# Router product on four column groups of TensorE, one-hot rows by one broadcast comparison, expert loads spread over two steps

## What was changed

The router's product changes sides. Before, each tile of 128 tokens was the held weight and the router's 8 columns were streamed past it. Now the router weight, padded with zeros to 32 columns, is held on the four column groups of 32, and 32-token pieces are streamed: one product of 256 columns for each group gives 8 tiles. The logits come out turned, so VectorE turns 32 x 32 blocks back and then adds the bias. The nine calls become four, with other places in the program, and the warm products of the opening are placed otherwise. The 32 one-hot rows are made by four comparisons of 128 x 1024 with both operands broadcast, instead of 32 of 128 x 128. The eight expert loads go from step 0 and the first half of step 1 to steps 0 and 1, two stores of normalised rows one to three groups later, and the constant rows of the experts from groups 4 and 5 of step 1 to groups 1 and 2 of step 2.

```diff
@@ -102,30 +102,33 @@
 TURN_AT = {PLACES[4 * q - 2]: q for q in range(2, QUADS)} | {ROWS_PLACE: 0, divmod(TURNS[4] - 1, NG): 1}
 FETCH_AT = {divmod(ROWS_TURN - 4 + t, NG): (t,) for t in range(12)}
 FETCH_AT |= {divmod(TURNS[4 * (t // 4) - 2] - (7, 6, 4, 3)[t % 4], NG): (t,) for t in range(12, SLOT_TILES)}
-EXPERT_AT = {(0, g): g for g in range(NG)} | {(1, 1): 6, (1, 2): 7}
-KEEP_ROWS_AT = {(0, 1): 0, (0, 2): 1, (0, 4): 2, (1, 2): 3}
+EXPERT_AT = {(0, 1): 0, (0, 3): 1, (0, 5): 2, (1, 0): 3, (1, 1): 4, (1, 3): 5, (1, 4): 6, (1, 5): 7}
+KEEP_ROWS_AT = {(0, 2): 0, (0, 4): 1, (1, 2): 2, (2, 0): 3}
 K_ON_ACT = 2
-CROW_AT = (1, 4)
-CROW_SPREAD_AT = (1, 5)
+CROW_AT = (2, 1)
+CROW_SPREAD_AT = (2, 2)
 FIRST_WEIGHTS_AT = (3, 0)
 
 
 XT_AT = {(0, g): (g + 3,) for g in range(2, 6)}
-LOGITS_AT = {divmod(g + 1, NG): ms for (_, g), ms in XT_AT.items()}
+ROUTE_SEQS = 4
+ROUTE_TILES = ROUTE_SEQS * T // P
+ROUTES = NB // ROUTE_SEQS
+LOGITS_AT = {divmod(4, NG): (2,), divmod(6, NG): (3,)}
 CHOOSE_AT, COUNT_AT, RANK_AT, SLOTS_AT = (1, 0), (1, 1), (1, 2), (1, 3)
 TILE_HOT_AT = (1, 4)
 ROW_HOT_AT = {(1, 5): 0, (2, 0): 1, (2, 1): 2, (2, 2): 3}
 IDS_AT, TILE_EXPERTS_AT = (2, 3), (2, 4)
 PROJECT_FIRST = {6: 2, 8: 3}
 TURN_FIRST = {(0, 4): 2, (0, 7): 3, (0, 9): 4}
-LOGITS_FIRST = {(0, 3): 0, (0, 5): 1, (0, 7): 2, (0, 9): 3, (1, 0): 4}
+LOGITS_FIRST = {(0, 7): 0, (1, 0): 1}
 MOMENTS_FIRST = {(0, 3): (16,), (0, 4): (17,), (0, 5): (18,), (0, 6): (19, 20), (0, 7): (21,), (0, 8): (22, 23), (0, 9): (24, 25), (0, 10): (26, 27),
                  (1, 0): (28, 29), (1, 1): (30,), (1, 2): (31,)}
 STATISTICS_FIRST = 3
 MAX_FIRST = (1, 2)
 WARM_SCORES = {(1, 9): 1, (2, 7): 2}
 WARM_TURN = {(0, 9): 1}
-WARM_FIRST = [(0, u) for u in (0, 1, 2, 9, 10)] + [(1, u) for u in range(NU)]
+WARM_FIRST = [(0, u) for u in (0, 1, 2, 3, 5, 9, 10)] + [(1, u) for u in range(NU)]
 
 
 
@@ -165,7 +168,7 @@
                 if i + 2 < NB:
                     vec.append(("max", i + 2, u))
             act += [("xT", m) for m in XT_AT.get((i, g), ())]
-            vec += [("logits", m) for m in LOGITS_AT.get((i, g), ())]
+            vec += [("logits", r) for r in LOGITS_AT.get((i, g), ())]
             if i + AHEAD < NB and g == PROJECT:
                 vec.append(("qk", i + AHEAD))
             if i + 1 < NB and g == TURN_MAX:
@@ -245,10 +248,10 @@
         later_b = cb[:, 2 * BLK + 2 * P:2 * BLK + 2 * P + 2 * (NT + 1) * E].rearrange("p (h c) -> p h c", h=2)
         iota_row = cb[:, 2 * BLK + 2 * P + 2 * (NT + 1) * E + 2:]
         one_b = cb[:, 2 * BLK + 2 * P + 2 * (NT + 1) * E:2 * BLK + 2 * P + 2 * (NT + 1) * E + 1]
-        dense = sb("dense", [P, 4 * P + E])
+        dense = sb("dense", [P, 4 * P + 32])
         w_raw = dense[:, 0:3 * P].rearrange("p (n d) -> p n d", n=3)
         wp_sb = dense[:, 3 * P:4 * P]
-        wr_sb = dense[:, 4 * P:4 * P + E]
+        wr_sb = dense[:, 4 * P:4 * P + 32]
         w_eff = sb("w_eff", [P, 2, P])
         w_v = sb("w_v", [P, 2, BLK])
         hT = sb("hT", [P, 2, NC_H, P])
@@ -275,6 +278,7 @@
 
 
         logits = sb("logits", [P, NT, E])
+        logits_turned = sb("logits_turned", [P, ROUTE_TILES, 32])
         onehot_b = sb("onehot_b", [P, NT, E], BF16)
         tile_counts = sb("tile_counts", [P, 2, P], BF16)
         r32 = sb("r32", [P, 6, NT])
@@ -322,7 +326,7 @@
 
 
         names = """x_in0 x_in1 x_in2 x_in3 x_in4 dense_in ident_in constants_in masks_in later_in br_in b1_in b1_pad b1_spread nmax_r2 zero_src lora_ps w_eff_done experts_in
-            var_done std_done nmr_done dve_seq xn_vec xn_pool xn_act lg_done part1_done part2_done part3_done
+            var_done std_done nmr_done dve_seq xn_vec xn_pool xn_act logits_turned_done part1_done part2_done part3_done
             q1_out0 q1_out1 q1_out2 q1_out3 q2_out0 q2_out1 q2_out2 q2_out3 q3_out0 q3_out1 q3_out2 q3_out3 nmax_zero max_zeroed0 max_zeroed1
             const_rows0 const_rows1 const_rows2 vd_zero vd_one onehot_done slots_done tile_place_done tile_hot_done row_hot_done rows_done tokens_done rows_kept tile_expert_done
             max_in0 max_in1 nmax1 nmax_r nmax2 nmax3
@@ -873,16 +877,17 @@
             m3 = [rt[:, c, :].rearrange("p (n e) -> p n e", e=E) for c in range(3)]
             iota3 = iota8.unsqueeze(1).to_broadcast(shape)
 
-            def keep_logits(m):
-
-                b0, b1 = XT[m]
-                tiles = slice(2 * b0, 2 * b1)
-                bank, emptied = wait_vec_full(dve, "logits", m)
-                if m == 0:
+            def keep_logits(r):
+
+                tiles = slice(ROUTE_TILES * r, ROUTE_TILES * (r + 1))
+                bank, emptied = wait_vec_full(dve, "logits", r)
+                dve.transpose(logits_turned[:, :, :].rearrange("p n e -> p (n e)"), bank[:, 0:ROUTE_TILES * 32]).then_inc(emptied, 1)
+                wait_vec_emptied(dve, "logits", r)
+                if r == 0:
                     dve.wait_ge(S["br_in"], 16)
                     dve.wait_ge(S["constants_in"], 16)
-                dve.tensor_tensor(logits[:, tiles, :], bank[:, 0:2 * (b1 - b0) * E].rearrange("p (n e) -> p n e", e=E),
-                                  br_sb[:, :].unsqueeze(1).to_broadcast([P, 2 * (b1 - b0), E]), ALU.add).then_inc(emptied, 1)
+                dve.tensor_tensor(logits[:, tiles, :], logits_turned[:, :, 0:E],
+                                  br_sb[:, :].unsqueeze(1).to_broadcast([P, ROUTE_TILES, E]), ALU.add).then_inc(S["logits_turned_done"], 1)
 
             def keep_xT(m):
 
@@ -892,8 +897,7 @@
 
             def choose():
 
-                for m in range(NX):
-                    wait_vec_emptied(dve, "logits", m)
+                dve.wait_ge(S["logits_turned_done"], ROUTES)
                 then(dve.tensor_reduce(r32[:, 0, :], logits[:, :, :], AX.X, ALU.max))
                 then(dve.tensor_tensor(m3[0], logits[:, :, :], r32[:, 0, :].unsqueeze(2).to_broadcast(shape), ALU.is_equal))
                 then(dve.tensor_tensor(m3[0], m3[0], iota3, ALU.mult))
@@ -945,9 +949,9 @@
             def row_onehot(c):
 
                 dve.wait_ge(S["later_in"], 16)
-                for n in range(8 * c, 8 * (c + 1)):
-                    last = dve.tensor_scalar(row_hot[:, n, :], iota_row, r32[:, 5, n:n + 1], None, ALU.is_equal)
-                last.then_inc(S["row_hot_done"], 1)
+                hot = [P, 8, P]
+                dve.tensor_tensor(row_hot[:, 8 * c:8 * (c + 1), :], iota_row.unsqueeze(1).to_broadcast(hot),
+                                  r32[:, 5, 8 * c:8 * (c + 1)].unsqueeze(2).to_broadcast(hot), ALU.is_equal).then_inc(S["row_hot_done"], 1)
 
             def keep_ids():
 
@@ -1058,8 +1062,8 @@
                         max_parts(1, 2 * g + 1)
                     for m in XT_AT.get((i, g), ()):
                         keep_xT(m)
-                    for m in LOGITS_AT.get((i, g), ()):
-                        keep_logits(m)
+                    for r in LOGITS_AT.get((i, g), ()):
+                        keep_logits(r)
                     if (i, g) == CHOOSE_AT:
                         choose()
                     if (i, g) == RANK_AT:
@@ -1162,13 +1166,16 @@
                                          w_v[:, a, :], start=(n == 0), stop=True, skip_group_check=True)
                 last.then_inc(full, 1)
 
-            def route(m):
-                b0, b1 = XT[m]
-                wait_act_emptied(pe, "xT", m)
-                bank, full = begin_vec("logits", m)
-                for n in range(2 * (b1 - b0)):
-                    last = pe.matmul(bank[:, n * E:(n + 1) * E], xnT_all[:, b0 + n // 2, n % 2 * P:(n % 2 + 1) * P], wr_sb,
-                                     start=(n == 0), stop=True, skip_group_check=True)
+            def route(r):
+
+                b0, b1 = ROUTE_SEQS * r, ROUTE_SEQS * (r + 1)
+                for m in sorted({XT_OF[b] for b in range(b0, b1)}):
+                    wait_act_emptied(pe, "xT", m)
+                bank, full = begin_vec("logits", r)
+                tokens = xnT_all[:, b0:b1, :].rearrange("p b t -> p (b t)").rearrange("p (n j t) -> p j n t", j=4, t=32)
+                for j in range(4):
+                    last = pe.matmul(bank[32 * j:32 * j + 32, 0:ROUTE_TILES * 32].rearrange("p (n t) -> p n t", t=32), wr_sb, tokens[:, j],
+                                     start=True, stop=True, skip_group_check=True)
                 last.then_inc(full, 1)
 
             def count_tiles():
@@ -1401,8 +1408,8 @@
                             values(i - steps_ago, burst)
                     for m in XT_AT.get((i, g), ()):
                         turn(m)
-                    for m in LOGITS_AT.get((i, g), ()):
-                        route(m)
+                    for r in LOGITS_AT.get((i, g), ()):
+                        route(r)
                     if i + AHEAD < NB and g == PROJECT:
                         project(i + AHEAD)
                     if i + 1 < NB and g == TURN_MAX:
@@ -1504,7 +1511,7 @@
     arrays = {
         "x": L0_attn_x,
```

(2 more changed lines are left out.)

## The computation

```python
xn = layernorm(x)                                   # x: 16 x 256 x 128
s = attention(xn)                                   # 16 heads of 8, LoRA on q, k, v, alibi, causal
indices = argmax(softmax(xn @ Wr + br))             # one of 8 experts for each token
out = zeros_like(xn)
for i in range(8):
    xi = xn * (indices == i)[..., None]
    out = out + relu(xi @ W1[i] + b1[i]) @ W2[i] + b2[i]
return x + s * silu(out)
```

## The kernel as it stood

| | |
|---|---|
| median of 3 runs | 297.89 us (297.36 to 300.98) |
| profiled execution: time, span | 300.16 us, 298.3 us |
| mean granted clock of TensorE in it | 0.978 |
| PE busy | 276.7 us (93%), 5234 matmuls |
| DVE busy | 225.2 us (75%) |
| ACT busy | 192.3 us (64%) |
| POOL busy | 134.4 us (45%) |

### One profiled run, no edit

One profiled execution on the slowest core, in us unless ns is written; L12 is line 12 of the kernel. 1 busy time (PEld: TensorE's weight loads), 2 busy tenths in 40 slices (PEclk: granted clock), 3 DMA queues, 4 the chain that ended last, 5 costly groups with the idle time before them and its releaser, 6 DMA issues.

```text
span 298.3 us, 12904 instructions
## 1 busy us (share of the span) xinstructions
PE 276.7 (93%) x5234; PEld 213.0 (71%) x5234; DVE 225.2 (75%) x512; ACT 192.3 (64%) x347; POOL 134.4 (45%) x210
## 2 busy tenths in 40 slices
PE   8989999969687999999999999999999999979982
PEld 3557556847465888888788887888888788857651
DVE  4686898699998467685866859586775868676996
ACT  3343246464467768878777877777787776648970
POOL 3171373113136467665756656565766524251000
PEclk9997999999999799999999999999999999999978
DMA  4799579781305133231424224142424313107533
GB/s 134 208 238 214 126 216 280 240 258 32 88 24 131 49 104 86 76 90 49 127 58 113 70 66 104 47 121 58 113 69 85 88 35 95 38 31 210 169 95 105
DMA packets 46810, 33.87 MB, mean 114 GB/s; under 512 B 5048, under 2 KB 44216, under 8 KB 46624
## 3 DMA queue, kind: packets, MB, share of 16 engines
q1 hardware_dynamic: 42520, 26.80, 33.1%
q0 software_dynamic: 2496, 5.12, 6.4%
q10 hardware_dynamic: 1736, 1.14, 1.7%
HBM read 13.17 MB, written 6.75 MB: 67 GB/s over the span
## 4 chain that ended last, share of the span: by engine, by line
PE 69%; DVE 19%; DMA 4%; issue 3%; POOL 1%; ACT 1%; ACTq 1%; SPq 0%; DVEq 0%; POOLq 0%
PE bank L1328 14%; PE bank L1336 12%; PE bank L1241 11%; PE bank L1293 11%; DVE row_max L784 5%; PE bank L1154 4%; PE bank L1249 3%; PE bank L1312 3%; PE bank L1161 3%; DVE w_slots L949 2%; DMA x_all<-x 2%; PE bank L1170 2%; PE bank L1221 2%; PE bank L1320 2%; PE bank L1147 1%
## 5 line engine op out<-in xcount | busy, mean ns | idle before, releaser
L784 DVE TENSOR_REDUCE row_max<-bank 128x2 f32<-128x512 f32 (+3 forms) x176 | 105.1, 625 | 21.8 <-PE bank L1229 19.3
L729 ACT ACTIVATE probs<-bank 128x512 f32<-128x512 f32 (+1 forms) x176 | 89.7, 558 | 45.6 <-PE bank L1249 45.2
L1241 PE MATMUL bank<-qk_stack 64*64 64x64 bf16 (+3 forms) x1024 | 61.1, 237 | 5.4 <-DVE row_max L784 2.5
L1221 PE MATMUL bank<-qk_stack 64*64 64x64 bf16 (+3 forms) x1024 | 61.5, 236 | 0.8 <-DMA qk_stack<-parts 0.6
L528 POOL DMA_INDIRECT expert_rows<-y_slot,token_of x39 | 38.6, 989 | 40.2 <-PE bank L1328 25.7
L514 POOL DMA_INDIRECT xs_slot<-normalised_rows,from_row x39 | 39.6, 1015 | 34.9 <-PE bank L1249 29.0
L1241 PEld LDWEIGHTS bank<-qk_stack 64*64 64x64 bf16 x1024 | 34.5, 108 | 21.7 <-issue 8.5
L711 ACT ACTIVATE w_slots<-w_all 128x1156 f32 x39 | 45.5, 1167 | 2.1 <-issue 1.3
L1293 PE MATMUL bank<-probs,v_diag 128*32 128x64 f32 (+3 forms) x1024 | 46.2, 308 | 0.7 <-DVE o_turned L992 0.5
L1017 DVE TENSOR_TENSOR hT<-bank,w_slots 128x512 f32<-128x512 f32 x39 | 26.9, 691 | 26.0 <-PE bank L1328 25.1
L1328 PE MATMUL bank<-xsT_slot,w_slots 128*128 128x128 f32 x312 | 45.2, 289 | 0.0
(11 more groups left out here) (130 smaller groups left out, 346.3 us busy)
## 6 DMA issues: line engine op xcount, KB each, us to landing
qk_stack<-parts SPq DMA_DIRECT2D x120, 64.0 KB, 2.0
qk_stack<-parts SPq DMA_DIRECT2D x32, 128.0 KB
w_all<-w_experts SPq DMA_DIRECT2D x8, 512.0 KB, 5.4
normalised_rows<-xn_all SPq DMA_DIRECT2D x4, 512.0 KB, 7.0
xn_all<-expert_rows SPq DMA_DIRECT2D x8, 256.0 KB, 4.5
out<-xn_all SPq DMA_DIRECT2D x7, 256.0 KB, 2.3
x_all<-x SPq DMA_DIRECT2D x3, 512.0 KB, 6.2
xs_slot<-normalised_rows,from_row POOLq DMA_INDIRECT x39, 2.8
```

The source lines that it names most:

```text
L729: act.activation(probs[:, m % PROBS, 0:w], bank[:, 0:w], ACT.Exp).then_inc(emptied, 1)
L784: dve.tensor_reduce(row_max[b % 2][:, n, pairs[0]:pairs[-1] + 1], bank[:, 0:ln_u * len(pairs)].rearrange("p (c k) -> p c k", k=ln_u), AX.X ...
L1221: pe.matmul(bank[to, c * ln_u:(c + 1) * ln_u], q[rows, p, n * BLK:(n + 1) * BLK], k[rows, p, 0:(n + 1) * BLK], start=(c == 0), stop=False, ...
L1241: pe.matmul(bank[rows, c * ln_u:(c + 1) * ln_u], k[rows, p, kb * BLK:(kb + 1) * BLK], q[rows, p, kb * BLK:], start=(c == 0), stop=False, s ...
```

## Expected

TensorE's program order was taken to bound the kernel to about 31 us and from 48 to 58, VectorE from 58 to 90, TensorE later; 297.9 - 2.8 - 2.5 = 292.6, put at 293.0 us, between 289.5 and 297.3.

## Timing with the edit

New time over old: 1.0095, so slower.

The changed kernel takes 300.68 us (median of 21 runs, 297.96 to 303.02) against 297.89 us for the kernel before (21 runs, 295.59 to 306.8). The ratio is 1.0095, 95% interval 1.0066 to 1.0124: slower by 2.8 us where 4.9 us less were forecast. The profiled execution of it took 302.9 us (span 301.1 us). The medians in this text take in slow runs too; the ratios leave out those more than 1.5% above the fastest of their kernel, the profiled executions of these two kernels (300.16 and 302.9 us) among them.

A forecast was written before the change was run, and what follows sets the result against it.

The forecast's parts named there:

- Constant rows and transfers, counted as zero: Steps 0 to 2: spreading loads and delaying stores counted as nothing; TensorE takes in the constant rows; rows needed only near 90 us.
- "nearby": One-hot rows: of 2.9 us less only 2.5 counted, since TensorE takes in the constant rows close by.
- The router's 2.8 us: Opening and steps 0 to 2: router products hold 5.6 us of the chain, 2.0 remain; 2.8 us less net.
- 0.5 forecast: Router on TensorE: a new call of eight products takes about 0.5 us with its start, judged from the attention values.
- The one-hot rows' 2.5 us: One-hot rows, 7.5 us of the chain: four comparisons at 1.13 us, 4.5 us together; 2.5 us less counted.
- The way to the other side that the prediction named: Late loads hold constant rows, last store holds first gather, about 5 us each; column groups serial; near 305 us; slower chance 0.05.

## Looking back

### Why the prediction was wrong

The main cause of the slowdown is one that the prediction counted as nothing: the constant rows of the experts were moved out of step 1, into a place in step 2 where TensorE is on the path. With the expert loads and row stores put back and the constant rows left in step 2 the kernel took 301.46 us, ratio 1.0139 to the kernel before (1.0083 to 1.0196); with the constant rows put back too it took 297.01 us, ratio 1.0009 (0.9965 to 1.0052). That is 1.3%, about 4 us, for the place alone (the first of the two over four runs). On the kernel before, the same move costs less: 298.39 us, ratio 1.0045 (1.0022 to 1.0068). Next to the forecast a second term missed by as much: the router's part, put at 2.8 us less, took 2.3 us more when it was run alone.

**Constant rows and transfers, counted as zero: the step that failed.** The prediction counted the move, and the spread transfers with it, as nothing. In step 1 mostly VectorE sets the pace, with the choice, ranks and slots of the tokens: in the kernel before, the constant rows stood nowhere on the chain of waits, and in the changed kernel with them and the transfers put back the 64 products stood on it for 1.88 us and their spread not at all. Moving them made step 1 shorter (17.4 us against 21.6, loads as before in both), but step 2 longer by more (21.6 against 14.4). In the changed kernel TensorE first stood 3.0 us for VectorE, behind the one-hot comparison; then its clock was at 1.2 GHz from 75.0 to 81.9 us, and the projection took 2.08 us and the constant rows 3.57; with their spread, 1.98 us, all of it lay on the chain of waits. The prediction took the TensorE work "nearby" as a reason to take 0.4 us off the one-hot gain; it should have put those products on the path. With twelve products of zeros put into the 3.0 us wait, the profiled execution kept 2.4 GHz there, step 2 took 18.6 us instead of 21.7, and the median went to a ratio of 1.0065 (1.0033 to 1.0096). That this is less than the 1.0095 of the change is likely, but the intervals overlap. The spread transfers as such did no harm that shows: with them in place of the old ones the ratio was 1.0095 instead of 1.0139, and these intervals overlap too.

The Trainium skill, "TensorE: Matmul & The Clock Gate", in its Part 1 on the clock gate, says that the clock follows how busy the engine has been of late; the rows here show the fall behind the idle stretch, and products of zeros in that stretch kept the clock up in that execution. In a kernel without weight loads or row stores between 46 and 52 us the same products kept the clock at 2.4 GHz for the projection (0.86 us) and the constant rows (1.88), but stood 2.70 us on the chain themselves, and nothing was gained: ratio 1.0053 without them, 1.0050 with them.

**The router's 2.8 us: the size of the work was right, what became of it was not.** Eight products of the new form took 0.57 us (0.5 forecast), and TensorE's time for the router fell from 8.2 us to 3.0. But in the opening none of it counted: with either form step 0 began at 40.3 us when the clock did not fall, since VectorE sets the end of that stretch. In step 0 it gave 1.8 us (step 1 began at 51.9 instead of 53.7 us). TensorE then ran out of instructions: with the router's part alone it stood 1.72 us at a pair of mask products, waiting on no semaphore, and went on 1.6 us after a 16 KB transfer of instructions had landed, which had begun late while the queues were full of weights and rows. The choice of the expert began at 56.08 us with the old router and with the new. With no loads or stores of weights and rows issued between 46 and 52 us the stop was gone and the choice began at 54.80 us; in the changed kernel, whose stop was 2.24 us, it began at 57.99. That the stop is the late instructions rests on this and on the times of the transfers: measured from the same instruction of TensorE's program they began 2.2 to 3.7 us later than with the queues nearly empty, and the five stops, 1.2 to 2.8 us, are in the same order. Alone on the kernel before, the router's part cost time: 299.77 us, ratio 1.0077 (1.0034 to 1.0120). The profiled execution of it is level with one of the old router at the choice, and 1.4 us shorter than its own median, so it doesn't show the loss. The cause of that loss is argued and not shown: seven of the eight profiled kernels with the new router had the clock at 1.2 GHz for a part of the stretch from 54 to 65 us, and neither of the two with the old one had; the mean granted clock, median over the runs, was 0.980 with the router's part alone and 0.990 for the kernel before beside it. A mean clock lower by 0.010 is 0.010 x 297 = 3.0 us of work left undone at full speed, an estimate for a path that TensorE sets throughout, and near the 2.3 us measured (0.0077 x 297.3). That less TensorE work brings the lower clock was not tested by itself.

**The one-hot rows' 2.5 us: mis-sized.** The prediction took 1.13 us for each of the four broadcast comparisons that replace the 32 small ones. With loads, stores and constant rows put back they took, on the chain, 2.68, 1.13, 1.13 and 1.79 us, 6.73 in all, against 2.80, 1.30, 1.30 and 1.90, 7.30 in all, for the old form in the same kernel otherwise: 0.6 us less. So the size of the work was right, and the first and the last are the miss: both began while a product of GpSimd ran, and both ended 1.08 us after it. In the changed kernel the first took 2.98 us (another of them 1.21) beside GpSimd's product of the tile numbers, from 71.89 to 74.23 us; the old form's first comparison stood behind the same product, 1.85 us where the others took 0.24. The prediction took all of the 2.92 us as work of the form and did not ask what the first eight waited for. The Trainium skill, "SBUF — State Buffer", section "SBUF: two separate sides", says that a VectorE operation with two SBUF inputs and a GpSimd operation that reads SBUF hold one port pair in turn, each for its whole instruction; the times of the new form agree. In the runs the one-hot part is worth more than its rows show, 1.0077 (1.0034 to 1.0120) without it and 1.0009 (0.9965 to 1.0052) with it, but these intervals overlap; where the rest comes from, if it is real, is open.

**The way to the other side that the prediction named did not happen.** The constant rows did not wait for the late loads, nor the first gather for the last store. It does exist: when five expert loads were put into step 1 and the constant rows stayed there, TensorE stood 4.3 us for the weights, and the kernel took 302.46 us.

Together: the router's part 1.0077, with the one-hot part 1.0009, with the constant rows late 1.0139, with the transfers spread 1.0095. Taking the transfers away from the stop as well gave 1.0053. In us, from 297.3: the router's part +2.3 where -2.8 was forecast, the one-hot part -2.0 where -2.5 was, the late constant rows +3.9 and the spread transfers -1.3 where nothing was, each with an interval of 1 us or more to either side.

### What to carry to other kernels

A product that costs little where another engine sets the pace has to be priced again when it is moved: ask for the new place which engine ends last there, and at what clock the work will run after the wait ahead of it. A saving on one engine is worth what the next wait leaves of it, so follow it to the first instruction that another engine sets, and look there for the time. And before a slow instruction's time is credited to a new form, ask whether it was work or a wait, by its other copies of the same shape.

### What the runs showed of the hardware that was not expected

- TensorE can stand still for want of instructions in straight-line code: 1.2 to 2.8 us at one place, in five kernels, where a 16 KB transfer of instructions began 2.2 to 3.7 us late while the other queues were full (DMA share 1.15 in the changed kernel), and not in the three whose loads and stores were moved away.
- A comparison on VectorE of 128 x 1024 with both operands broadcast took 1.21 us alone and 2.98 us beside a GpSimd product of two SBUF operands, 1.08 us of them after that product had ended.
- Column groups gave what the attention values promised: eight products of 256 columns in f32 in 0.57 us at 2.4 GHz, 0.90 us at the lower clock.
